# Down projection of tiles 1 to 7 as seven block products, and attention rows of tiles 2 to 7 turned by TensorE

**Profile.** How to read it: one execution, slowest core, us unless ns; L and a number is a source line. 1 busy time by engine, 2 the same in 40 slices (tenths; PEclk the granted TensorE clock), 3 DMA queues, 4 the chain that set the end, 5 groups by cost and what they waited for, 6 DMA issues and landing times.

```text
span 1560.5 us, 24118 instructions; the slowest of 8 cores (1551.8 to 1560.5 us)
## 1 busy us (share of the span) xinstructions
PE 1525.6 (98%) x8888; PEld 726.0 (47%) x8888; DVE 624.4 (40%) x1041; ACT 462.6 (30%) x679; POOL 212.7 (14%) x398
## 2 busy tenths in 40 slices
PE   5899999999999999999999999999999999999998
PEld 2444445444454444544445444454445444455444
DVE  0663126432374323642237322472225623266213
ACT  1542233322333223332233322333223322233110
POOL 7002120011100111011110111101111011100100
PEclk9999999999999999999999999999999999999999
DMA  9998975499865989469883798748977489783911
GB/s 146 198 191 145 162 132 104 92 171 162 135 109 91 172 148 141 95 108 171 156 140 68 135 175 147 122 88 135 174 138 129 92 136 169 128 141 80 167 26 55
DMA packets 126531, 205.68 MB, mean 132 GB/s; under 512 B 56528, under 2 KB 64848, under 8 KB 126416
## 3 DMA queue, kind: packets, MB, share of 16 engines
q0 software_dynamic: 62624, 157.31, 64.5%
q1 hardware_dynamic: 63792, 46.82, 11.5%
HBM read 316.81 MB, written 16.78 MB: 214 GB/s over the span
## 4 chain that ended last, share of the span: by engine, by line
PE 94%; DMA 3%; ACT 1%; DVE 1%; issue 1%; POOL 0%; SPq 0%; DVEq 0%; ACTq 0%; POOLq 0%
PE sc L536 42%; PE dn L421 21%; PE dn L490 7%; PE pvb L334 5%; PE dn L334 5%; PE dn L341 3%; PE pvb L341 2%; PE sc L334 2%; PE sc L382 2%; PE pvb L401 2%; DMA wv<-wv_d 2%; DMA gu<-wgu_d 1%; PE sc L341 1%; DMA y_fm<-y_fm 0%; DMA rotb<-qraw 0%
## 5 line engine op out<-in xcount | busy, mean ns | idle before, releaser
L536 PE MATMUL sc<-y_fm,gu 128*128 128x512 bf16 (+1 forms) x2656 | 585.8, 376 | 2.0 <-DMA gu<-wgu_d 1.6
L536 PEld LDWEIGHTS sc<-y_fm,gu 128*128 128x128 bf16 x2656 | 258.5, 98 | 310.6 <-issue 2.9
L901 DVE TENSOR_TENSOR h_sb<-pt,sc 128x512 bf16<-128x512 bf16 x190 | 130.6, 688 | 629.0 <-PE sc L536 591.4
L421 PE MATMUL dn<-wd,h_sb 128*128 128x512 bf16 x1512 | 337.8, 379 | 0.0
L701 ACT ACTIVATE pt<-sc,consts 128x512 bf16<-128x512 f32 x190 | 130.4, 687 | 321.4 <-PE sc L536 321.3
L421 PEld LDWEIGHTS dn<-wd,h_sb 128*128 128x128 bf16 x1512 | 142.6, 98 | 169.7
L666 ACT ACTIVATE pt<-sc,consts 128x1024 f16<-128x1024 f32 x112 | 129.7, 1200 | 215.0 <-PE sc L382 214.9
L1044 POOL DMA_DIRECT2D gu<-wgu_d x165 | 87.2, 529 | 612.4 <-PE sc L536 572.2
L490 PE MATMUL dn<-wo,attn_fm 128*128 128x512 f16 x496 | 112.1, 379 | 0.0
L862 DVE SCALAR_TENSOR_TENSOR r<-dn,consts,y_tm 128x512 f32<-128x512 f32 x62 | 46.6, 751 | 109.6 <-PE dn L421 109.6
L805 DVE TENSOR_TENSOR pt<-pt,mask 128x1024 f16<-128x1024 f16 x112 | 74.7, 686 | 23.0 <-ACT pt L666 21.3
(11 more groups left out here) (167 smaller groups left out, 1161.7 us busy)
## 6 DMA issues: line engine op xcount, KB each, us to landing
gu<-wgu_d POOLq DMA_DIRECT2D x165, 512.0 KB, 7.2
qk<-wqk_d POOLq DMA_DIRECT2D x96, 256.0 KB, 7.6
out_tm<-r SPq DMA_DIRECT2D x31, 512.0 KB, 3.6
rotb<-qraw SPq DMA_DIRECT2D x224, 64.0 KB, 5.5
xt<-x_tm POOLq DMA_DIRECT2D x30, 256.0 KB, 5.9
x<-x_fm POOLq DMA_DIRECT2D x14, 512.0 KB, 13.1
wd<-wgu_d POOLq DMA_DIRECT2D x12, 512.0 KB, 72.4
wd<-wd_d POOLq DMA_DIRECT2D x24, 256.0 KB, 11.4
```

What stands on the lines that cost most here:

```text
L421: mm = e.matmul(out=bank(D_BANK[p]), lhsT=h_sb[:, hc * TILE + w * 128:hc * TILE + (w + 1) * 128], rhs=wd[:, hc * 1024 + half * 512:hc * 10 ...
L536: mm = e.matmul(out=bank(b0 + part)[:, w0 * 128:w1 * 128], lhsT=wt[:, part * 1024 + dc * 128:part * 1024 + (dc + 1) * 128], rhs=y_fm[:, dc ...
L901: e.tensor_tensor(out=h_sb[:, hc * TILE:(hc + 1) * TILE], in0=a_sb[hc % 2], in1=bank(gu_bank(t, hc) + 1), op=ALU.mult).then_inc(G["h"], 1)
```

**Timings so far.**

| | before |
|---|---|
| median of 3 runs (range) | 1559.4 us (1559.03 to 1564.38) |
| the profiled execution: time, span of its slowest core | 1562.03 us, 1560.5 us |
| spans of the 8 cores | 1551.8 to 1560.5 us |
| TensorE (PE) busy | 1525.6 us (98%) |
| VectorE (DVE) busy | 624.4 us (40%) |
| ScalarE (ACT) busy | 462.6 us (30%) |
| mean granted TensorE clock of the cores | 0.997 to 0.999 |
| moved by the core's DMA engines | 205.68 MB, mean 132 GB/s |
| the chain of work that ended last | PE 94%, DMA 3%, ACT 1%, DVE 1% |

**Reference program.**

```python
# x: [16, 2048, 1024]; every core has two sequences
qkv = x @ W_qkv; q, k, v = split(qkv)            # 16 heads of 64
# windows of 128 rows; each looks at itself and at the window before it
attn = softmax(mask(rope(q / 8) @ rope(k).T)) @ v
x = layernorm(x + attn @ W_out)
wg, wu, wd = w_gate / 127, w_up / 127, w_down / 127     # int32 weights, hidden 3072
h = silu(x @ wg.T) * (x @ wu.T)
x = layernorm(x + h @ wd.T)                      # the down projection: 3072 -> 1024
```

**Change tried.** The hidden dimension is cut into two halves of 12 chunks, the tile's rows into windows (0, 1) and (2, 3), and the output columns into two halves. Each pair of windows w and w + 2 then gets its down projection from seven products of 12 matmuls over sums and differences of these blocks, instead of four blocks of 24: 14 products of 12 a tile in place of 8 blocks of 24. Tile 0 keeps the old form.

- VectorE makes the sums and differences of h (`sum_h`, `form_1`, `form_6`, `form_3`) for every tile, those of the weights once, in the stage of tile 1 (`sum_w7`, `form_w`). It folds each product into the rows with one addition (`add`), 14 a tile in place of 8.
- Three of the seven weight operands do not fit in SBUF. They are written once to a scratch in HBM, nine pieces of 512 KB, and come back for each of tiles 2 to 7 and for the last projection; in the attention stages 15 such loads are issued.
- In tiles 2 to 7 the rows of windows 0 to 2 are transposed by TensorE into bank 7 and copied out by ScalarE, none by DMA.
- The normalized rows y are f16 instead of bf16.

```diff
+SEQ = [(2, 0), (6, 0), (1, 0), (5, 0), (3, 0), (4, 0), (7, 0), (7, 1), (2, 1), (6, 1), (5, 1), (1, 1), (3, 1), (4, 1)]
+TARGET = {1: (1, 1, -1), 2: (0, 1, -1), 3: (0, 1, 1), 4: (0, 0, 1), 5: (1, 1, 1), 6: (1, 0, -1), 7: (1, 0, 1)}
...
+            def product(k, i, c0=0, c1=KC):
+
+                m, pair = order_of(k)[i]
+                t, tail, n = k + 2, k == NK - 1, 14 * k
...
+                    elif i in (8, 9):
+                        e.wait_ge(G["r1"], 8 * t + i - 7)
+                    elif i >= 2:
+                        e.wait_ge(G["m_ad"], n + {2: 2, 3: 1, 4: 3, 5: 5, 6: 4, 7: 6, 10: 9, 11: 10, 12: 12, 13: 13}[i])
...
+                    mm = e.matmul(out=bank(product_bank(k, i)), lhsT=h_form(k, m, pair)[:, c, :], rhs=rhs,
+                                  start=(c == 0 and m in (2, 6, 7)), stop=(c == KC - 1), skip_group_check=True)
...
             def transp(t, w):
                 e.wait_ge(G["nrm"], 8 * t + 2 * w + 2 if t else 7 + w // 2)
-                src = attn_tm if t else attn0[w]
-                dst = tr16_0[w % 2] if t == 0 else tr16
+                src = attn_of(t, w) if t else attn0[w]
+                dst = tr16_0[w % 2] if t == 0 else tr16 if w == 3 else tr16_2
+                if t > 1 and w == 2:
+                    e.wait_ge(G["r1"], 8 * t + 4)
+                elif t > 1 and w < 2:
+                    e.wait_ge(G["m_ad"], 14 * (t - 2) + (7, 11)[w])
...
+                        elif p == 4:
+                            transp(t, 0)
+                            product(k, 7)
+                            outp(t, 0)
+                        elif p == 5:
+                            product(k, 8)
+                            product(k, 9)
+                            product(k, 10)
+                        elif p == 6 and t < NT - 1:
+                            transp(t, 1)
+                            product(k, 11)
+                            outp(t, 1, (0,))
+                            product(k, 12)
+                            outp(t, 1, (1,))
...
+                probabilities(5)
+                if not nxt:
+                    keep_y1(k)
+                add(k, 8)
+                y_norm(t, 0)
+                finish(k, 1)
+                add(k, 9)
+                form_3(k, 1, 8)
+                if (t + 1) % TPS:
+                    carry()
+                add(k, 10)
+                probabilities(6)
...
+                else:
+                    ring_forms(t, 0)
+                    aside_forms(t, 3)
+                    xt_load(4 * t + 1)
...
+                    ring_forms(t, 1)
...
+                    aside_forms(t, 6)
+                    ring_forms(t, 2)
+                    xt_load(4 * t + 2)
...
+                    e.wait_ge(G["m_mm"], use_of(k, 6, 1))
+                    if nxt:
+                        x16_load(t + 1, 0)
+                        x16_load(t + 1, 1)
```

More of the change, by code:

```diff
@@ L58, with order_of, product_bank, same_target @@
 QUARTER_BANK = [7, 0]
+SEQ = [(2, 0), (6, 0), (1, 0), (5, 0), (3, 0), (4, 0), (7, 0), (7, 1), (2, 1), (6, 1), (5, 1), (1, 1), (3, 1), (4, 1)]
+TAIL = [(6, 0), (2, 0), (1, 0), (5, 0), (3, 0), (7, 0), (4, 0), (7, 1), (6, 1), (2, 1), (1, 1), (5, 1), (3, 1), (4, 1)]
+NK = NT - 1
+KC = HC // 2
+TARGET = {1: (1, 1, -1), 2: (0, 1, -1), 3: (0, 1, 1), 4: (0, 0, 1), 5: (1, 1, 1), 6: (1, 0, -1), 7: (1, 0, 1)}
+FORMS_NEEDED = {(6, 0): 4, (1, 0): 4, (3, 0): 5, (1, 1): 6, (6, 1): 7, (3, 1): 8}
+IN_RING = [(6, 0), (7, 1), (3, 1)]
+RING_OF = {(6, 0): 0, (7, 0): 1, (7, 1): 1, (3, 1): 2}
+ASIDE = {(3, 0): 0, (6, 1): 1}
+SCRATCH = {6: 0, 3: 1, 7: 2}
+ROWS = [0, 2, 3, 1]
+TAIL_ROWS = [2, 0, 3, 1]
+def order_of(k):
+    return TAIL if k == NK - 1 else SEQ
+def product_bank(k, i):
+    m, pair = order_of(k)[i]
+    if k == NK - 1:
+        return 7 if m in (2, 5, 7) or (m, pair) == (4, 1) else 6
+    return 7 if m in (2, 5) or (m, pair) == (7, 0) else 6
+def same_target(k, i):
+    m, pair = order_of(k)[i]
+    return [j for j, (n, p) in enumerate(order_of(k)) if p == pair and TARGET[n][:2] == TARGET[m][:2]]
+def rows_done(k):
+    done, nth = {}, 0
+    for i, (m, pair) in enumerate(order_of(k)):
+        if same_target(k, i)[-1] == i:
+            nth += 1
+            w = pair + 2 * TARGET[m][0]
+            done.setdefault(w, []).append((i, nth))
+    return done
 def o_bank(t, w, half):
-    if t == 0:
-        return 7 - half
     if w == 2 and t == NT - 1:
         return half
-    return 6 + half
+    if t == 1 or w == 3 and 0 < t < NT - 1:
+        return 6 + half
+    return 7 if w == 1 and t else 7 - half
+def use_of(k, m, pair):
+    return 14 * k + SEQ.index((m, pair)) + 1
 def bank_of(t, i):
@@ L147, in build_core_program @@
         gu = [sb(f"gu{i}", [128, 2048], BF16) for i in range(3)]
-        qk = [sb(f"qk{i}", [128, 1024], F16) for i in range(3)]
+        qk_all = sb("qk_all", [128, 3072], F16)
         h_sb = sb("h_sb", [128, HC * TILE], BF16)
@@ L153, in build_core_program @@
         vhat = sb("vhat", [128, 5 * 1040], F16)
-        qraw = [sb(f"qraw{i}", [128, 1024], F16) for i in range(2)]
-        rotb = [sb(f"rotb{i}", [128, 1024], F16) for i in range(2)]
+        turn = sb("turn", [128, 4096], F16)
         pt = [sb(f"pt{i}", [128, 1024], F16) for i in range(2)]
@@ L278, in ring, with stream_slot, h_form, attn_of @@
             hc = n - HC * (NT - 1)
-            return n if hc < 0 else HC * (NT - 1) + 3 * (hc // 9) + hc % 9
+            return (n if hc < 0 else HC * (NT - 1) + 3 * (hc // 9) + hc % 9) + 9 * max(0, n // HC - 1)
+        def stream_slot(t, s):
+            return HC * t + 9 * (t - 2) + s if t < NT else HC * (NT - 1) + 9 + 9 * (NT - 2) + s
+        h4 = h_sb.ap().rearrange("p (c w n) -> p c w n", c=HC, w=WPT)
+        wd3 = wd.ap().rearrange("p (c n) -> p c n", c=HC)
+        by_chunk = lambda ap: ap.rearrange("p (c n) -> p c n", c=KC)
+        x16b, yfb, qkb = x16.ap().bitcast(BF16), y_fm.ap().bitcast(BF16), qk_all.ap().bitcast(BF16)
+        four = lambda ap: ap.rearrange("p (c n) -> p c n", c=4)
+        aside = [x16b[:, 0:2048], x16b[:, 2048:4096], yfb[:, 0:2048]]
+        def h_form(k, m, pair):
+            if m == 2:
+                return h4[:, 0:KC, pair, :]
+            if m == 4:
+                return h4[:, KC:HC, pair, :]
+            if m == 7:
+                return h4[:, KC:HC, pair + 2, :]
+            if m == 5:
+                return h4[:, 0:KC, pair + 2, :]
+            if pair == 1:
+                return {1: h4[:, 0:KC, 0, :], 6: h4[:, 0:KC, 2, :], 3: h4[:, KC:HC, 0, :]}[m]
+            if m == 3:
+                return by_chunk(yfb[:, 2048:3584])
+            return by_chunk(qkb[:, 0:1536] if m == 6 else qkb[:, 1536:3072])
+        other_tm = turn[:, 2048:3072]
+        def attn_of(t, w):
+            return other_tm if t > 1 and w % 2 else attn_tm.ap()
+        def row_buf(k, w):
+            if w == 3 or w == 0 or w == 1 and k < NK - 1:
+                return r2[w // 3].ap()
+            if k < NK - 1:
+                return turn.ap().bitcast(F32)[:, 0:1024]
+            return x16.ap().bitcast(F32)[:, 1024 * (w % 2):1024 * (w % 2) + 1024]
+        def row_st(w):
+            return G["out_st2"] if w == 2 else out_st[w // 3]
+        tail_home = {6: wo.ap().bitcast(BF16)[:, 0:6144], 3: wv.ap().bitcast(BF16)[:, 2048:8192]}
         def in_gx(t, hc):
@@ L438, in d_bank_free, with last_halves @@
+            def last_halves():
+                for q in range(2):
+                    for c in range(KC):
+                        mm = e.matmul(out=bank(QUARTER_BANK[q])[:, 0:256], lhsT=h_form(NK - 1, 4, 1)[:, c, :],
+                                      rhs=wd3[:, KC + c, 256 * q:256 * q + 256],
+                                      start=(c == 0), stop=(c == KC - 1))
+                    mm.then_inc(G["m_mm"], 1)
             def d_bank_free(t, p):
[L440 to L443, removed]
@@ L485, in outp, with out_half @@
                         e.wait_ge(G["exp"], 16 * t + 15)
+                    elif (w, half) in ((1, 1), (2, 0)) and t > 1:
+                        e.wait_ge(G["r1"], 8 * t + 2 * w + half)
+                    elif t > 1:
+                        e.wait_ge(G["m_ad"], 14 * (t - 2) + {(0, 0): 7, (0, 1): 8, (1, 0): 11, (2, 1): 14}[w, half])
                     else:
                         e.wait_ge(G["r2"], 8 * (t - 1) + 2 * w + 3 + half)
[L489 to L493, removed]
+                    out_half(t, w, half)
+            def out_half(t, w, half):
+                for f in range(DC):
+                    mm = e.matmul(out=bank(o_bank(t, w, half)), lhsT=attn_fm[:, f * 128:(f + 1) * 128],
+                                  rhs=wo[:, f * 1024 + half * 512:f * 1024 + (half + 1) * 512],
+                                  start=(f == 0), stop=(f == DC - 1))
+                mm.then_inc(G["o_mm"], 1)
             def y_transp(t, w):
@@ L498, in y_transp @@
                     e.wait_ge(G["ty_ev"], w)
+                if t == NT - 1 and w == 3:
```

(260 more changed lines are left out.)

410 lines of the change are left out of this document (298 added, 112 removed).

**Predicted.** TensorE, busy 98% of the span, was taken as the bound, so the matmul count sets the time. 1559.4 - 37.5 (matmuls) + 9 (transposes) + 12 (handovers) gave about 1543 us, range 1527 to 1563.

**After the run.** About level: a run takes 0.25% more time than it did.

Over 19 runs each, the changed kernel takes 1564.56 us (lowest 1561.25) and the kernel before 1559.69 us. Run against run the ratio is 1.0025, with a 95% interval from 1.0018 to 1.0033: slower by a quarter of one per cent, about 3.9 us. The medians are over all 19 runs, the ratio only over those without a die at a lower granted clock. 1543 us was forecast.

The account below looks back on a forecast made before the run.

Parts of the forecast that it names:

- 24 matmuls fewer in each of seven tiles, 37.5 us: Down projection on TensorE: 192 matmuls a tile become 168, at 0.223 us each, giving back 37.5 us over seven tiles.
- The added transposes, 9 us: TensorE: 18 added window transposes of 8 small matmuls, 144 in all, at most 0.077 us each, taken as 9 us.
- Handovers to VectorE, 2 us a tile, worst at the second transpose: Attention stage: TensorE waits for VectorE's added work, 2 us a tile, 12 us over six tiles; second transpose worst.
- DMA has room in the attention stage ...; I charge nothing for the 15 loads.: Attention stage: DMA shares of 0.25 to 0.68 leave room, so the 15 loads of 512 KB cost nothing.
- the same 2 us as for the others: Last tile's attention stage: the handover charge of 2 us a tile, taken over six tiles.
- The other side: Attention stage: 15 loads fill DMA's room, 6 to 7 us lost a tile, about 1570 us; slower by over 0.5%: 0.15.
- the terms of matmuls and transposes: TensorE's two terms: 37.5 us given back by fewer down-projection matmuls, 9 us added by window transposes.
- The last projection: End of the kernel: its down projection also saves 24 matmuls at 0.223 us each, within the 37.5 us.

**Why the prediction was wrong.**

The main cause: the change saves about 25 us on TensorE (36.4 us of matmuls less 11 us of transposes, below) and the kernel became 3.9 us slower, so waits take back some 29 us. The DMA traffic that the change adds or moves is 16 us of them: with that traffic cut to a sixteenth (transfers to and from the scratch, and four weight loads of the last tile) the ratio to the kernel before falls from 1.0025 to 0.9924, 0.0101 of 1560 us or 15.8 us. VectorE's four added sums of h in each attention stage are 5 us: with them cut to a twelfth as well it falls to 0.9892, another 5.0 us. The intervals of these two ratios overlap, so the split is rougher than the sum of 20.8 us. No run takes the remaining 8 us apart. With all this thinned, TensorE's busy time from tile 1's attention stage on is 24 us below the kernel before (median core), but it idles 6.0 us more in the attention stages of tiles 2 to 7 and 1.6 us more after them; on the slowest core no wait of tiles 2 to 7 is over 0.9 us, and 1.8 us of them are for additions.

Two limits: thinned loads both share the engines less and land earlier, and the experiments do not part these two. And the kernel before was not run with thinner traffic; in its trace TensorE waits for DMA only 2.0 us (weights 1.6, y 0.4) apart from the first value weights, so it had little to gain.

*24 matmuls fewer in each of seven tiles, 37.5 us.* Right, and slightly large: a product of 12 now takes 2.60 us in the chain of work that ended last, 0.217 us each, so the 168 matmuls saved are 36.4 us. TensorE's busy time in tile 4's attention stage fell from 76.62 to 73.64 us, transposes included.

*The added transposes, 9 us.* Slightly small. A block of 8 takes 0.55 to 0.61 us in that chain; 19 of them (18, and one more of y in the last tile, which was not counted) are about 11 us.

*Handovers to VectorE, 2 us a tile, worst at the second transpose, where the addition was to come some 2 us late.* Right in place, and near in size for the tile: in tile 4 that transpose waits 1.0 us for the addition, and all waits of the stage come to 2.3 us, 0.5 of them DMA's. Over tiles 2 to 6 TensorE idles 2.0 us a tile on the median core, and 1.4 us with the DMA traffic thinned.

```profile
PE dn L596 <- DVE r L1188: 1.0, 1, 1.0
PE dn L562 <- DMA gu<-wform_d: 0.5, 1, 0.5
PE dn L562 <- DVE turn L1188: 0.4, 1, 0.4
PE dn L646 <- ACT attn_fm L876: 0.2, 1, 0.2
PE dn L562 <- DVE r L1188: 0.2, 1, 0.2
```

*"DMA has room in the attention stage ...; I charge nothing for the 15 loads."* This step failed. Shares of 0.25 to 0.68 in three ten-microsecond stretches said that the engines had time left, but not that what shares them would land (arrive complete) as quickly as before. They were also the emptier part of the stage; its start, just ahead of them, shows 1.18 and 0.92 (the number before the last):

```profile
610.00:620.00 10.00, 10.00 (x101) 5.49 (x100) 6.20 (x13) 4.26 (x4) 0.00 (x0) 1.00 1.18 144
620.00:630.00 10.00, 10.00 (x74) 4.99 (x73) 5.47 (x10) 3.12 (x5) 0.00 (x0) 1.00 0.92 167
```

In tiles 2 to 6 most transfers still land in time: TensorE waits 2.2 us for DMA over the five on the slowest core, and with the traffic thinned the five fall from 380.9 to 377.3 us on the median core. More of the price stands where there is no slack:

- Tile 1, for which nothing was charged. The nine pieces are written to HBM while three windows' attention rows still go through DMA. Those six transposes land in 10.3 us in the median instead of 3.6 (the middle numbers below, before and then after), TensorE waits 3.1 us for them on the slowest core, and the stage grew from 77.5 us to 81.0 on the slowest core and 79.4 in the median. With the stores thinned it is 77.5 again.

```profile
DMA to landing us min/median/max: 2.4/3.6/11.9
```

```profile
DMA to landing us min/median/max: 3.4/10.3/11.9
```

- The last tile, for which the same 2 us as for the others were charged. The ring of three buffers holds operands from the scratch until late in the stage, so the first gate-and-up loads of this tile, issued around the stage's start before, are now queued just ahead of the last transpose of y. That lands in 13.3 us in place of 3.1; with the four loads ahead of it thinned alone it lands in 4.8. Two more waits there are the ring's operands, landing up to 17.7 us after issue (2.5 us on TensorE), and a buffer whose store takes 8.3 us. The stage was to fall by some 2 us and rose from 65.5 to 70.2 us in the median and 74.4 on the slowest core. With both kinds of traffic thinned it is 65.2 us.
- The two cores of a pair. They end 7.4 to 14.0 us apart in each of 16 runs, 0.0 to 6.9 us before, and the metric is the slower one. The gap opens all along: the four later cores of the traced run are 2.3 us behind in tile 1's attention stage, 3.5 us in those of tiles 2 to 6 and 3.6 us in tile 7's (means). With the scratch transfers thinned alone they differ by 4.1 us in the median, with all the traffic thinned by 3.6 us, with the sums thinned too by 2.0 us.

The Trainium skill, "HBM Reference", section "Specifications (TRN2)", says that the two cores of a domain share its bandwidth. That fits neighbours that part this far only when the scratch traffic is there; no run here had one core of a pair alone, so why one of them stays behind is open.

The other side was named in the forecast: 15 loads a tile that fill the room, forms or the next tile's inputs late, 6 to 7 us lost a tile, about 1570 us. Late landings were the right mechanism, but its size and place were not: on the median core the middle tiles lost 0.7 us each to the traffic, 3.6 of 12.0 us in all stages, and the other 8.4 us fell on tile 1 and the last tile, the two ends of the pipeline. Without that price the forecast is nearly met: with the traffic thinned the kernel takes 0.9924 of the time before, 1547.6 us on the forecast's scale, 4 to 5 us above it, of which the terms of matmuls and transposes are 3 us.

*The last projection* was to give its 5.4 us as well. From the last gate-and-up stage's start to the end it gave 1.8 us on the median core, 3.4 us where TensorE's clock had not fallen; the other 2 us are mostly more idle time there, 8.2 us instead of 6.6. The wait for y cost twice. Below are stretches after, the wait itself and what follows it; the number before the last two is the granted clock.

```profile
1427.20:1431.70 4.50, 0.04 (x1) 0.01 (x1) 2.88 (x5) 0.30 (x1) 0.00 (x0) 0.99 0.79 145
1431.70:1435.00 3.30, 3.28 (x11) 1.62 (x12) 0.55 (x1) 0.29 (x1) 0.00 (x0) 0.50 0.02 5
1435.00:1437.00 2.00, 2.00 (x14) 1.20 (x13) 0.00 (x0) 0.00 (x0) 0.00 (x0) 1.00 0.00 0
```

In the chain of work that ended last, the transpose and the first 32 matmuls behind it (start, us, what), after and then before:

```profile
1417.90 13.30 DMA y_fm<-y_tm
...
1431.72 6.96 PE sc L696 x32
```

```profile
1425.41 3.08 DMA y_fm<-y_tm
...
1428.73 5.36 PE sc L536 x32
```

After 4.5 us of idling the granted clock is 0.50, the lower level of 1.2 GHz, and the same 32 matmuls take 6.96 us instead of 5.36. So that wait costs 4.5 + 1.6 us. The Trainium skill, "TensorE: Matmul & The Clock Gate", section "What's actually happening", has the same two levels, the lower after idling; the trace agrees.

**What to carry to other kernels.**

A DMA share below one shows that bytes would fit, not that a transfer will land in time: when a change adds traffic, list for each stage the transfers with little slack and what is queued just ahead of them, the first and the last stage above all, since here the steady ones hid most late landings. A change that keeps ring buffers occupied longer also moves the loads that used to fill them early; find where they go. And with the slowest core as the metric, traffic has to be judged on the later core of a pair, not on the mean.

**What the runs showed of the hardware.**

- A DMA transpose of 128 rows of y lands in 3.1 to 4.4 us in the last tile before, in 13.3 us behind four weight loads of 512 KB and one of 256 KB issued within the 4 us before it, and in 4.8 us when those four are cut to a sixteenth. The Trainium skill, "DMA: Bandwidth & Descriptors", section "Queues, rings and completion order", says that each engine takes packets from its queues in turn; the traces show that this does not keep a small transfer of one queue quick beside a loaded other one.
- Neighbouring cores that run the same program end 7.4 to 14.0 us apart, in every pair of 16 runs, with 250 GB/s a core to and from HBM over the span, and not always the same one is late. With 214 GB/s they differ by 0.0 to 6.9 us in 28 runs of the kernel before, with 217 GB/s (scratch transfers thinned) by 0.2 to 10.4 us, 4.1 us in the median.
- TensorE's granted clock fell to half after a wait of 4.5 us late in the kernel, and the 32 matmuls behind it took 1.6 us more. On six of the eight cores it fell, after waits of 2.8 to 4.5 us; on two, after 2.8 and 2.9 us, it did not.
